# Self-loops inside the transposed adjacency, packed last pairs and interleaved first sums in the second network of a two-network graph kernel

## The diff under test

- VectorE adds the identity to the diagonal blocks of the transposed adjacency during the last layer (`added_loops`), with a check of the entries that grow; the eight identity matmuls per chunk go.
- The last pair of half-blocks holds only 53 nodes. Its four pieces (two half-blocks, two f16 halves) are packed into one tile of weights (VP, ZP, by DMAs) and one tile of adjacency (CTL, by ScalarE), so that one matmul takes the place of four: 48 + 1 matmuls per chunk.
- dinv is turned, stored to DRAM and loaded with a broadcast; the fifty matmuls and seven copies that spread it go.
- The hidden input lies in HT, the state's buffer, not in the space of AT, and is computed during the last layer; its high f16 halves still wait for the last sum.
- Three PSUM banks take the sums in turn, and the first two sums of each pass are taken in turns by groups of four half-blocks. The decoder's products move to other places between the gates and the sums.

```diff
+        CTL = sb("CTL", [128, SC], FP8)
+        junk = CTL[:, 0:N]
+        tail16 = H16[:, 0, TL - 1, 0, :]
...
+        assert L % 2 == 1
+        diag = comb[:, 1, 0:256].bitcast(BF16).rearrange("p (s r) -> p s r", r=2)
+        full_own = H16[:, 0, TL - 1, :, :].rearrange("p h f -> p (h f)").bitcast(FP8).rearrange("p (s r) -> p s r", r=2)
+        over = sb("over", [128, NG], F32)
+        dinvT = comb[0:T, 1, 256:384]
...
-        U32 = late([P, TL, F], F32)
+        U32 = HT[:, 0:2 * FG * F].rearrange("p (t f) -> p t f", f=F)
+        U32L = nS[:, 0:2 * F].rearrange("p (t f) -> p t f", f=F)
+        hidden2 = lambda k, u0, nu: U32[0:k, u0:u0 + nu, :] if u0 < 2 * FG else U32L[0:k, u0 - 2 * FG:u0 - 2 * FG + nu, :]
+        SUM1, SUM2 = (1, 0, 6), (0, 7, 1)
...
+            def packed(tile, halves, done):
+
+                for r in range(2):
+                    k = rows2(TL - 2 + r)
+                    for h in range(2):
+                        sp.dma_start(tile[64 * r + 32 * h:64 * r + 32 * h + k, :], halves[0:k, TL - 2 + r, h, :]
+                                     ).then_inc(done, 16)
+
+            sp.wait_ge(scales_turned, 1)
+            sp.dma_start(scale_dram[:, :], dinvT[:, :]).then_inc(scales_stored, 16)
+            sp.wait_ge(scales_stored, 16)
...
+            sp.dma_start(dinvB, scale_dram.rearrange("a b -> (a b)")[0:N].unsqueeze(0).to_broadcast([128, N])
+                         ).then_inc(scales_broadcast, 16)
...
+            sp.wait_ge(packs_cleared, 2)
+            sp.wait_ge(input2_lo, NC)
+            packed(VP, V16, input2_packed)
+            sp.wait_ge(projected_lo, NC)
+            packed(ZP, Z16, projected_packed)
...
+            pool.wait_ge(input_product, (L - 1) * NC)
+            pool.memset(over[:, :], 0.0).then_inc(diag_set, 1)
+            pool.memset(diag[:, :, :], 0.0).then_inc(diag_set, 1)
+            pool.wait_ge(diag_set, 2)
+            pool.affine_select(out=diag[:, :, :], in_=diag[:, :, :], compare_op=ALU.not_equal, fill=1.0,
+                               base=0, pattern=[[-1, 2 * P], [1, 2]], channel_multiplier=2).then_inc(diag_set, 1)
...
-                if c == NC - 5:
-                    pool.wait_ge(sum_ready, L * NC)
-                    pool.memset(V16[:, TL - 2:TL, :, :], 0.0).then_inc(late_ones_set, 1)
+                if c == 3:
+                    for c1 in range(4):
+                        low_half(c1)
                     pool.memset(Z16[:, TL - 2:TL, :, :], 0.0).then_inc(late_ones_set, 1)
                     pool.memset(onesL, 1.0).then_inc(late_ones_set, 1)
-                    low_half(0)
-                if c >= NC - 5:
-                    low_half(c - NC + 6)
-            low_half(NC - 1)
...
+            def added_loops(g):
+
+                if g == FG:
+                    dve.wait_ge(columns_moved, 16 * T)
+                    dve.wait_ge(diag_set, 3)
+                    dve.wait_ge(state_moved[NC - 1], 16 * (L - 1))
+                k, w = (P, 2 * P) if g < FG else (32, 64)
+                own = CT2[0:k, g, 2 * P * g:2 * P * g + w, :]
+                link(nc.vector.scalar_tensor_tensor(full_own[0:k, 0:w, :], own, 14.5, diag[0:k, 0:w, :], ALU.is_gt, ALU.mult,
+                                                    accum_out=over[0:k, g:g + 1], saturate=False))
+                nc.vector.tensor_tensor(own, own, diag[0:k, 0:w, :], ALU.add, saturate=False).then_inc(loops_added, 1)
...
+                    if l == L - 1 and c < 5:
+                        for g in ((FG, 0, 1), (2, 3, 4), (5, 6, 7), (8, 9, 10), (11,))[c]:
+                            added_loops(g)
+                    if l == L - 1 and c == NC - 1:
+                        for c1 in range(4):
+                            high_half(c1)
...
-                        if l == L - 1 and c == NC - 1:
-                            high_half(0)
...
-                    if l == L - 1 and c >= 3:
-                        if NC - 1 <= c <= NC:
-                            high_half(c - NC + 2)
-                        decoder_bias(c - 3)
-                        if c >= 4:
-                            norm_scales(c - 4)
-                        decoded(c - 3)
-                        if c >= NC:
-                            high_half(c - NC + 3)
+                    if l == L - 1 and c == 4:
+                        checked_loops()
+                    if l == L - 1 and 2 <= c < NC:
+                        decoded(c - 2)
+                        norm_scales(c - 2)
+                    if l == L - 1 and c == NC:
+                        high_half(4)
+                        decoder_bias(c - 2)
+                        decoded(c - 2)
+                        norm_scales(c - 2)
+                    if l == L - 1 and c == NC + 1:
+                        decoder_bias(c - 2)
+                        decoded(c - 2)
+                        high_half(5)
+                        norm_scales(c - 2)
+                        high_half(6)
...
-            def aggregate2(bank, w, n0, halves, c, ready=None, between=None):
-
-                for u in range(TL):
-                    if between is not None and u % TC == 0:
-                        between(u // TC)
-                    if ready is not None and u % TC == 0:
-                        pe.wait_ge(*ready(u // TC))
-                    for h in range(2):
-                        nc.tensor.matmul(bank[:, 0:w], halves[:, u, h, :], CT2[:, u // 2, n0:n0 + w, u % 2],
-                                         start=(u == 0 and h == 0), stop=False)
-                u0, nu = CU[c]
-                for u in range(u0, u0 + nu):
-                    k = rows2(u)
-                    for h in range(2):
-                        last = nc.tensor.matmul(bank[:, nodes(u, n0)], halves[0:k, u, h, :], ident16[0:k, 0:k],
-                                                start=False, stop=(u == u0 + nu - 1 and h == 1))
-                return last
...
+                    if l == L - 1 and 2 <= c:
+                        decode1(c - 2)
                     if 1 <= c <= NC:
                         gates(l, q - 1, c - 1)
-                    if l == L - 1:
-                        if c == 1:
-                            permute_scales()
-                        if 2 <= c:
-                            decode1(c - 2)
-                        if 3 <= c:
-                            decode2(c - 3)
-
-
-            def last_decodes(g):
-
-                if g == 1:
-                    gates(L - 1, L * NC - 1, NC - 1)
-                if g == 2:
-                    decode1(NC - 2)
-                    decode2(NC - 3)
-                if g == 3:
-                    decode1(NC - 1)
-                    decode2(NC - 2)
-                if g == 4:
-                    decode2(NC - 1)
-                if g >= 2:
-                    for c in range(2 * g - 4, min(2 * g - 2, NC)):
-                        column_scales(c)
-
-            def column_scales(c):
-
-                t0, nt = CH[c]
-                if c == 0:
-                    pe.wait_ge(roots_ready, len(NORMS) + 1)
-                    pe.wait_ge(update_gate, L * NC)
-                if c >= 2:
-                    pe.wait_ge(scales_copied, c - 1)
-                k = rows(t0)
-                for j in range(nt):
-                    last = nc.tensor.matmul(PS[RB + c % 2][:, j * P:j * P + k],
-                                            dinv[0:k, t0 + j:t0 + j + 1].to_broadcast([k, 128]),
-                                            ident[0:k, 0:k], start=True, stop=True)
-                last.then_inc(scales_product, 1)
+                    if l == L - 1 and c == 1:
+                        permute_scales()
+                    if l == L - 1 and 2 <= c:
+                        decode2(c - 2)
...
+            def partial_sum(bank, c, halves, g, ready=None):
+
+                n0, w = CH[c][0] * P, width(c)
+                if ready is not None:
+                    pe.wait_ge(ready, g + 1)
+                for u in range(TC * g, TC * g + TC):
+                    for h in range(2):
+                        nc.tensor.matmul(PS[bank][:, 0:w], halves[:, u, h, :], CT2[:, u // 2, n0:n0 + w, u % 2],
+                                         start=(u == 0 and h == 0), stop=False)
+
+            def last_pairs_sum(bank, c, tile, done):
+
+                n0, w = CH[c][0] * P, width(c)
+                nc.tensor.matmul(PS[bank][:, 0:w], tile[:, :], CTL[:, n0:n0 + w], start=False, stop=True).then_inc(done, 1)
...
+            pe.wait_ge(columns_moved, 16 * T)
+            pe.wait_ge(loops_added, NG)
+            partial_sum(SUM1[0], 0, V16, 0, input2_lo)
+            partial_sum(SUM1[0], 0, V16, 1, input2_lo)
+            gates(L - 1, L * NC - 1, NC - 1)
+            partial_sum(SUM1[0], 0, V16, 2, input2_lo)
+            decode1(NC - 2)
+            partial_sum(SUM1[0], 0, V16, 3, input2_lo)
+            decode2(NC - 2)
+            pe.wait_ge(sum_copied, L * NC)
+            partial_sum(SUM1[1], 1, V16, 0)
```

(178 more changed lines are left out.)

86 lines of the change are left out of this document (17 added, 69 removed).

## The computation

```python
h = relu(layernorm(x))
# first network: encoder, five rounds of message passing, decoder
h = relu(h @ enc_w1.T + enc_b1) @ enc_w2.T + enc_b2
for w in conv_w:                                  # 5 layers
    agg = segment_sum((h @ w)[src], dst)
    h = GRU(agg, h)
x = x + sigmoid(relu(relu(h) @ dec_w1.T + dec_b1) @ dec_w2.T + dec_b2)

# second network: A + I, scaled on both sides by dinv = deg ** -0.5
h = relu(layernorm(x))
h = spmm(h)                                       # sum of dinv[row] * dinv[col] * h[col]
h = relu(h @ W1.T + b1)                           # 128 -> 256
x = x + spmm(h) @ W2.T + b2                       # 256 -> 128, taken before the sum in the kernel
```

## Baseline

| | before |
|---|---|
| time, median of 3 runs (lowest to highest) | 823.85 us (823.43 to 824.17) |
| profiled execution's own time | 826.45 us |
| its span | 824.5 us |
| mean granted clock of TensorE | 0.983 |
| TensorE busy | 763.0 us, 93% of the span |
| VectorE busy | 313.4 us, 38% |
| ScalarE busy | 310.3 us, 38% |
| GpSimd busy | 39.1 us, 5% |
| ScalarE's copy of a full sum, mean of the group (35 copies) | 544 ns |
| VectorE's 128x512 gate product, mean of the group (35) | 682 ns |

### Its profile

One profiled execution on the slowest core, in us unless ns is written; L12 is line 12 of the kernel. 1 busy time (PEld: TensorE's weight loads), 2 busy tenths in 40 slices (PEclk: granted clock), 3 DMA queues, 4 the chain that ended last, 5 costly groups with the idle time before them and its releaser, 6 DMA issues. The chain is left out here.

```text
span 824.5 us, 9620 instructions
## 1 busy us (share of the span) xinstructions
PE 763.0 (93%) x3997; PEld 395.2 (48%) x3997; DVE 313.4 (38%) x607; ACT 310.3 (38%) x425; POOL 39.1 (5%) x45
## 2 busy tenths in 40 slices
PE   2389999899899999999999999999998899999996
PEld 2256666444444444444444445444455445564553
DVE  4999988341403114112321233122447501012111
ACT  0388888552624236223452344012126202121000
POOL 4200000000000000000000000200004300000000
PEclk9989999999999999999999999999998999999999
DMA  6000010532501214021230223400000000000001
GB/s 165 7 1 2 1 68 2 94 67 34 89 2 22 55 34 82 1 44 34 48 68 0 44 47 62 119 1 0 1 17 1 0 1 1 1 1 1 27 14 42
DMA packets 78080, 26.72 MB, mean 32 GB/s; under 512 B 69779, under 2 KB 77307, under 8 KB 78032
## 3 DMA queue, kind: packets, MB, share of 16 engines
q1 hardware_dynamic: 75264, 24.34, 13.9%
q10 hardware_dynamic: 2528, 1.06, 0.5%
q0 software_dynamic: 240, 0.66, 0.3%
HBM read 6.43 MB, written 2.58 MB: 11 GB/s over the span
## 5 line engine op out<-in xcount | busy, mean ns | idle before, releaser
L1069 PE MATMUL PSA<-AT,H 128*128 128x512 fp8e3 (+1 forms) x1522 | 288.9, 349 | 5.8 <-DMA H<-yS 5.4
L1069 PEld LDWEIGHTS PSA<-AT,H 128*128 128x128 f16 x1522 | 131.5, 98 | 165.9 <-issue 14.5
L944 DVE SCALAR_TENSOR_TENSOR rS<-PSA,bias,rS 128x512 f32<-128x512 f32 (+1 forms) x35 | 23.9, 682 | 312.2 <-ACT rS L1443 312.0
L1408 ACT ACTIVATE aggS<-PSA 128x512 f32<-128x512 f32 (+1 forms) x35 | 19.0, 544 | 254.5 <-PE PSA L1110 244.1
L1365 ACT ACTIVATE AT<-PSA 128x1000 fp8e3<-128x1000 f32 (+1 forms) x79 | 92.2, 1236 | 25.9 <-PE PSA L1015 25.8
L762 DVE TENSOR_TENSOR CT<-CT 128x2048 bf16<-128x2048 bf16 x80 | 92.5, 1207 | 6.1 <-PE PSA L1015 4.7
L1082 PE MATMUL PSA<-CT,H 128*128 128x512 fp8e3 (+1 forms) x364 | 74.6, 364 | 5.8 <-POOL H L673 5.8
L1082 PE MATMUL PSA<-CT,AT 128*128 128x512 fp8e3 (+1 forms) x364 | 70.3, 352 | 0.0
L1337 ACT ACTIVATE junk<-AT 128x3125 fp8e3<-128x3125 fp8e3 (+1 forms) x25 | 69.9, 2795 | 0.0
L1015 PE MATMUL PSA<-CT 128*128 128x125 bf16 x625 | 47.6, 230 | 20.9 <-DVE CT L762 17.9
L1015 PEld LDWEIGHTS PSA<-CT 128*128 128x128 bf16 x625 | 41.6, 102 | 34.5 <-DVE CT L762 23.5
(11 more groups left out here) (151 smaller groups left out, 644.1 us busy)
## 6 DMA issues: line engine op xcount, KB each, us to landing
H<-in_x SPq DMA_DIRECT2D x1, 1536.0 KB
out<-AT SPq DMA_DIRECT2D x6, 256.0 KB
comb_scratch<-CT SPq DMA_DIRECT2D x1, 960.0 KB, 4.1
comb<-comb_scratch SPq DMA_DIRECT2D x5, 192.0 KB, 3.1
H<-yS SPq DMA_TRANSPOSE x48, 2.5
H<-in_x SPq DMA_DIRECT2D x1, 512.0 KB, 7.3
CT<-AT SPq DMA_TRANSPOSE x25, 4.0
CT<-in_conv_wT ACTq DMA_DIRECT2D x1, 320.0 KB
```

What stands on the lines that cost most here:

```text
L1069: last = nc.tensor.matmul(bank[:, 0:w], H16[:, l % 2, t, h, :], AT3[:, t, n0:n0 + w], start=(t == 0 and h == 0), stop=(t == T - 1 and (h = ...
```

## Measured

Faster: a run takes 2.8% less time than it did.

| | before | after |
|---|---|---|
| time, median (lowest to highest) | 823.64 us (822.60 to 824.17, 4 runs) | 801.24 us (800.84 to 802.24, 4 runs) |
| ratio, 95% interval | | 0.9722 (0.9700 to 0.9744) |
| profiled execution's own time, its span | 826.45, 824.5 us | 802.24, 799.7 us |
| mean granted clock of TensorE | 0.983 | 0.988 |
| TensorE busy | 763.0 us | 735.3 us |

A forecast was written before the change was run, and what follows sets the result against it. TensorE was taken to set the time in the second network. Some 34 us of removed matmuls, idle time and slow clock, less 7 us of new waits, gave 27 us net: 797 us, 789 to 806 us in 8 of 10 cases.

The forecast's parts named there:

- Removed work: Second network's sums and scale spreading: fewer TensorE matmuls, 17.8 us in twelve full chunks, about 0.6 narrow, about 5.6 scales.
- Idle time and slow clock: Between last layer and first complete sum: 6.3 us idle and some 4 us of slow matmuls, most of which could go.
- The decoder's ReLU of chunk 4: Last layer's chunk loop: TensorE would wait about 5 us, as ScalarE first packs two chunks, about 2.6 us.
- the 2 us for the packed last pairs: After the gates near 617 us, TensorE's wait for the packed last pairs may cost 2 us more.
- The slower side: 28 packing copies and 26 loop passes not hiding behind last layer's sums: 33 us against 27, 830 us; chance 0.03.

## Review

### Why the prediction was right in its size, and where one step failed

The forecast was 797 us (789 to 806) and the time is 801.24 us: the direction and the size were right, and the sum was 4 us too favourable. That it came so near is in part luck: the removed work was worth some 2 us more than forecast and the rest of the change some 6 us less.

**Main cause.** TensorE bounds the second network (before, it was busy for 118.6 of the 125.8 us from the last sum of the first network to the second pass of sums), and the change takes matmuls away from it. With all the removed matmuls put back, and everything else of the change left, the kernel took 827.5 us; with those of the sums alone put back (the self-loops and the last pairs), 820.3 us. The removed work is therefore worth 26 us, more than the whole gain of 22.4 us, and the rest of the change costs about 3 us: with all matmuls back the kernel was 0.37% (0.22 to 0.53%) slower than the kernel before.

**Removed work: right, some 2 us too small.** The prediction had 1.48 us per full chunk, 18.4 us with the narrow ones, and 5.6 us for the fifty scale matmuls, 24.0 in all. Measured: 19.1 us for the sums (18.3 by the ratios) and 7.2 us for the scale matmuls. For a sum of 512 columns the trace has 10.36 us for 48 matmuls, 0.216 us each. The Trainium skill, page "TensorE: Matmul & The Clock Gate", section "Wait — 56ns, not 53.3ns?", gives 215.7 ns from start to start for 512 columns at the full clock; the trace agrees.

**Idle time and slow clock: wrong step.** The prediction added 6.3 us of idle time and some 4 us of slow matmuls to the gain and took 7 us back, so that the new order would bring 3 us net; with all matmuls back, the rest of the change cost 3 us. The traces of the two kernels, one of each, say where. From the last sum of the first network to the second pass of sums it is 15.5 us less, and the removed matmuls there are 14.8 us by the prediction's terms (six chunks at 1.48, 0.3 for the narrow one, 5.6); one decoder product of 0.9 us moved ahead of the stretch as well, so that the new order gave about nothing there in place of 3 us. In the second pass, for which the prediction had only the removed matmuls, 9.2 us by the same terms, it is 7.1 us less.

The turns (the first two sums of a pass taken alternately, a group of four half-blocks at a time) did remove the waits for the hidden input, and that is much: with the first three sums done one after another the changed kernel took 817.0 us, with waits of 6.1 us for the input of chunk 5 and 3.9 us for the packed last pairs (the 53 last nodes in one tile), and a granted clock of 0.50 behind the first. But new waits took their place, 8.4 us at the decoder against 6.3 us without work before. The slow clock did shrink: the granted clock was 0.85 over 34.5 us before, and 0.86 over 12 us and 0.96 over the 41 us behind them after.

- The decoder's ReLU of chunk 4, which stands behind ScalarE's packing of the last two chunks: the mechanism was named and held. TensorE waited 4.14 us for the state of chunk 4, because the decoder's first product now stands ahead of the gates, and 1.77 us for the ReLU; the prediction put about 5 us on the ReLU alone. With the gates put first again the kernel took 800.8 us, not to be told from 801.2, and the wait for the ReLU grew to 7.6 us: the first wait lay almost wholly in the shadow of the second. With the packing of the last two chunks moved away as well it took 797.0 us. The packing measured 3.66 us where 2.6 were estimated.
- Not foreseen: 2.48 us for the ReLU of chunk 5, which stands behind the hidden input of chunk 4 on ScalarE. No experiment took this wait by itself; in the two kernels with the gates first it was 0.33 and 0.99 us.
- Foreseen and absent: the 2 us for the packed last pairs. TensorE has no wait for them in the trace, as the turns give it other matmuls first.
- Not foreseen, and in the second pass: the matmul that sums the kernel's check of its values stands directly before the second chunk to be turned back, whose bank waits for an output that VectorE makes only after the check. TensorE waits 1.85 us, and in the profile of the changed kernel the next 48 matmuls take 12.05 us instead of 10.36; in three other profiles with the same wait they took 10.36, so this 1.7 us comes in some executions and not in others. With the check's matmul moved two groups earlier, the wait and the slow matmuls are gone from the trace, 3.2 us of the second pass; the time was 800.4 us, which does not confirm it beyond its interval.

**The slower side: did not happen.** The prediction's way to end slower was that the self-loops added on VectorE (24 passes of 0.69 us for the full blocks) and the 28 packing copies on ScalarE (16.0 us) would not hide. They hide behind the last layer's sums: up to 607 us TensorE's only wait in that layer is 1.9 us for the state's DMA, as before. Only the packing of the last two chunks, where the sum that should hide it is 53 columns wide, is seen.

### What to carry to other kernels

Work taken off the bounding engine is paid out in full only if nothing else ends last in that stretch: the same removed matmuls left 817.0 us where the first sums came one after another and 801.2 us where they were taken in turns. When one wait goes away and the time stands still (4.1 us of wait gone here, and 0.5 us of time), look on the next engine in the chain for the operation that was late all the time, and price the row of work on that engine, not the wait. The short chunk at the end of the loop hid little: its sum took 1.4 us of TensorE, and the packing placed behind it took 3.66 us. What is placed "behind the sums" is better placed behind the wide ones.

### What was not expected of the hardware

A wait can cost more than its length. With the first sums done one after another, after 6.7 us in which TensorE had almost nothing to do, eight matmuls of 512 columns took 3.59 us (1.89 us at the full clock) at a granted clock of 0.50, the lower of the two levels (1.2 of 2.4 GHz), and after the next wait 48 of them took 12.5 us instead of 10.4. The Trainium skill, page "TensorE: Matmul & The Clock Gate", section "What's actually happening" in Part 1, says that the throttled state is the default and that activity releases it; the trace agrees. The waits that this kernel adds (6.08, 3.93, 0.40 and 0.31 us) are 10.7 us, 9.4 us net, as the ReLU of chunk 4 was waited for 1.3 us less; it took 15.8 us more by the medians, 14.7 by the ratios.

The same wait does not always bring the slow clock, and this moves executions of the same instructions apart. Behind a wait of 2.77 us in the first layer, the same gates took 0.5 to 0.9 us more per pair from start to start in the profiled execution of the kernel before than in that of the changed one, and the profiles were 3.2 us apart before the change's part began. The wait of 1.85 us at the check was followed by 48 matmuls in 12.05 us in three profiles and in 10.36 us in three others. The same section of the Trainium skill says that the number of slow matmuls at a kernel's start varies from run to run; these traces show the like behind waits in the middle of a kernel. A difference of 1 us in the whole time of this kernel was not resolved by four runs.
